# A mixture-of-experts FFN stage: layer norm and gate at the tile's start, two accumulator sets of four banks, chunks of six experts

### Which function is being tuned?

```python
weights, indices = _gate(xt, gate_w)          # softmax, 2 of 4 groups, top 4 of 16
c = zeros((T, 16)).at[arange(T)[:, None], indices].add(weights)
h1 = einsum('td,edi->tei', xt, w1)            # 16 experts, D = 1024, I = 512
h3 = einsum('td,edi->tei', xt, w3)
a = silu(h1) * h3
y = einsum('tei,eid,te->td', a, w2, c)
z = silu(xt @ ws1) * (xt @ ws3) @ ws2         # shared part: two more experts
x = x + (y + z)                               # xt = layernorm(x)
```

### Which lines change?

Layer norm, gate and broadcast of a tile's combine weights stand at the tile's start, and use the banks that the expert matmuls use (the layer norm is the shared helper `ln_tile`; the broadcasts rotate over banks 4 to 7). h1 has banks 0 to 3 and h3 banks 4 to 7, and their groups alternate. Chunks have 6 experts (3 a tile instead of 5), the down product has 8 banks, the experts' output buffer `asl` grows by half, and W2 has two buffers instead of four, the third and later experts of a chunk being loaded inside the down phase. The four transposes of the gate are in bf16 instead of f32, and VectorE instead of ScalarE copies them out.

```diff
-FFN_CHUNKS = ((0, 1, 2, 3), (4, 5, 6, 7), (8, 9, 10, 11), (12, 13, 14, 15),
-              (16, 17))
+FFN_CHUNKS = (tuple(range(0, 6)), tuple(range(6, 12)), tuple(range(12, 18)))
...
-            w2f = [sbp(f"w2f{i}", [128, 4 * D], BF16) for i in range(4)]
-            asl = sbp("asl", [128, 4 * 4 * 512], BF16)
+            asl = sbp("asl", [128, 6 * 4 * 512], BF16)
...
+            w2f = [sbp(f"w2f{i}", [128, 4 * D], BF16) for i in range(2)]
...
-            ln7(0)
-            gate7(0)
-            cbc7(range(NE))
             for tt in range(n5):
                 xn = xn2[tt % 2]
-                for ci, chunk in enumerate(FFN_CHUNKS):
+                ln_tile(x8, tt, lambda p: (xn[:, p * 512:(p + 1) * 512], xn,
+                                           ("p", p)), lns, "ln2")
+                gate(tt, xn)
+                for e in range(NE):
+                    pc = ps8[4 + e % 4]
+                    pe(lambda t, e=e, pc=pc: t.matmul(
+                        pc[:, :], c_sele[:, e * 128:(e + 1) * 128], gcfm[:, :],
+                        start=True, stop=True),
+                       r=[(c_sele, None)] + [(gcfm, ("t", j)) for j in range(4)],
+                       w=[(pc, None)])
+                    acte(lambda s, e=e, pc=pc: s.activation(
+                        call[:, e * 512:(e + 1) * 512], pc[:, :], AF.Identity),
+                        r=[(pc, None)], w=[(call, ("e", e))])
+                for chunk in FFN_CHUNKS:
                     ldst(w2f[0], ("w2", chunk[0]))
                     if len(chunk) > 1:
                         ldst(w2f[1], ("w2", chunk[1]))
-                    if len(chunk) > 2:
-                        ldst(w2f[2], ("w2", chunk[2]))
                     for ei, e in enumerate(chunk):
...
-                        acte(lambda s: s.activation(
-                            sil[:, 0:512], ps8[0][:, :], AF.Silu),
-                            r=[(ps8[0], None)], w=[(sil, ("i", 0))])
-                        for ib in range(4):
-                            hb = HB[ib][1]
                             for cb in range(PB):
-                                pe(lambda t, o=ps8[hb][:, :],
+                                pe(lambda t, o=ps8[4 + ib][:, :],
...
-                    for ei, e in enumerate(chunk):
-                        for db in range(7):
-                            ymms(db, ei, e)
-                        if ei == 0 and len(chunk) > 3:
-                            ldst(w2f[3], ("w2", chunk[3]))
-                    drain(0)
-                    for ei, e in enumerate(chunk):
-                        ymms(7, ei, e)
-                    for db in range(1, PB):
-                        drain(db)
-                    if tt + 1 < n5:
-                        if ci == 0:
-                            ln7(tt + 1)
-                        elif ci == 1:
-                            gate7(tt + 1)
-                        elif ci == 2:
-                            cbc7(range(0, 8))
-                        elif ci == 3:
-                            cbc7(range(8, NE))
+                    for ei, e in enumerate(chunk):
+                        wb2 = w2f[ei % 2]
+                        for db in range(PB):
+                            for ib in range(4):
+                                pe(lambda t, o=ps8[db][:, :],
+                                   l=wb2[:, ib * D + db * 128: ib * D + (db + 1) * 128],
...
+                        if ei + 2 < len(chunk):
+                            ldst(w2f[ei % 2], ("w2", chunk[ei + 2]))
+                    for db in range(PB):
...
```

More of the change, by code:

```diff
@@ L169, in build_nc @@
     dident = nc.dram_tensor("ident_b", [128, 128], BF16, kind="ExternalInput").ap()
-    didf = nc.dram_tensor("ident_f", [128, 128], F32, kind="ExternalInput").ap()
     dcv = nc.dram_tensor("cvals", [128, 8], F32, kind="ExternalInput").ap()
@@ L540, in ffn @@
                 nc.sbuf_tensor(_nm(n), s, dt))
+            lns = mk_ln_scratch(sbp)
             xn2 = [sbp(f"xn2_{i}", [128, PB * 512], BF16) for i in range(2)]
-            w2f = [sbp(f"w2f{i}", [128, 4 * D], BF16) for i in range(4)]
-            asl = sbp("asl", [128, 4 * 4 * 512], BF16)
+            asl = sbp("asl", [128, 6 * 4 * 512], BF16)
             sil = sbp("sil", [128, 4 * 512], BF16)
@@ L554, in ffn @@
             gr4 = sbp("gr4", [128, 4])
-            gctm = sbp("gctm", [128, 64])
+            gctm = sbp("gctm", [128, 64], BF16)
             gcfm = sbp("gcfm", [16, 512], BF16)
             c_sele = sbp("c_sele", [16, NE * 128], BF16)
-            c_idf = sbp("c_idf", [128, 128])
+            c_id = sbp("c_id", [128, 128], BF16)
             sq(lambda e: e.dma_start(c_sele[:, :], dsele), w=[(c_sele, None)])
-            sq(lambda e: e.dma_start(c_idf[:, :], didf), w=[(c_idf, None)])
-            l_stats = sbp("l_stats", [1, 1024])
@@ L562, in ffn @@
[L562 to L639, removed]
@@ L641, in gate7, with gate @@
-            def gate7(tt):
-                xn = xn2[tt % 2]
+            sq(lambda e: e.dma_start(c_id[:, :], dident), w=[(c_id, None)])
+            w2f = [sbp(f"w2f{i}", [128, 4 * D], BF16) for i in range(2)]
+            seq = [(t_, e_) for t_ in range(n5) for e_ in range(NEX)]
+            wbuf = lambda gi: (W0, W1)[gi % 2]
+            ldst(wbuf(0), ("w13", seq[0][1]))
+            tk.fence("pool")
+            def gate(tt, xn):
+                pg = ps8[4]
                 for tbl in range(4):
@@ L644, in gate7 @@
                     for cb in range(PB):
-                        pe(lambda t, o=B7[:, tbl * 16:(tbl + 1) * 16],
+                        pe(lambda t, o=pg[:, tbl * 16:(tbl + 1) * 16],
                            l=xn[:, cb * 512 + tbl * 128: cb * 512 + (tbl + 1) * 128],
@@ L649, in gate7 @@
                                o, l, r_, start=st, stop=sp, skip_group_check=True),
-                           r=[(xn, ("p", cb)), (gwS, None)], w=[(B7, None)],
+                           r=[(xn, ("p", cb)), (gwS, None)], w=[(pg, None)],
                            inc=(cb == PB - 1))
@@ L655, in gate7 @@
                 bc16 = lambda a: a.rearrange("p (t g) -> p t g", t=4)
-                bcg = lambda a: a.unsqueeze(2).broadcast_to((128, 4, 4))
-                dve(lambda v: v.tensor_copy(gL[:, :], B7[:, 0:64]),
-                    r=[(B7, None)], w=[(gL, None)])
+                dve(lambda v: v.tensor_copy(gL[:, :], pg[:, 0:64]),
+                    r=[(pg, None)], w=[(gL, None)])
                 dve(lambda v: v.reduce_max(gm4[:, 0:4], v3(gL[:, :]), axis=AX.X),
@@ L672, in gate7 @@
                     r=[(gE, None), (gr4, None)], w=[(gS, None)])
+                bcg = lambda a: a.unsqueeze(2).broadcast_to((128, 4, 4))
                 dve(lambda v: v.reduce_max(bc16(gma[:, :]), v16(gS[:, :]), axis=AX.X),
@@ L712, in gate7 @@
                     pe(lambda t, tbl=tbl: t.transpose(
[L713 to L716, removed]
+                        ps8[5][:, :].bitcast(BF16)[0:16, tbl * 128:(tbl + 1) * 128],
+                        gctm[:, tbl * 16:(tbl + 1) * 16], c_id[:, :]),
+                       r=[(gctm, None), (c_id, None)], w=[(ps8[5], None)])
@@ L717, in gate7 @@
+                    dve(lambda v, tbl=tbl: v.tensor_copy(
                         gcfm[:, tbl * 128:(tbl + 1) * 128],
[L718 to L722, removed]
-                    pe(lambda t, e=e: t.matmul(
-                        B7[:, :], c_sele[:, e * 128:(e + 1) * 128], gcfm[:, :],
-                        start=True, stop=True, skip_group_check=True),
-                       r=[(c_sele, None)] + [(gcfm, ("t", j)) for j in range(4)],
-                       w=[(B7, None)])
-                    acte(lambda s, e=e: s.activation(
-                        call[:, e * 512:(e + 1) * 512], B7[:, :], AF.Identity),
-                        r=[(B7, None)], w=[(call, ("e", e))])
@@ L732, in ffn @@
-            seq = [(t_, e_) for t_ in range(n5) for e_ in range(NEX)]
-            wbuf = lambda gi: (W0, W1)[gi % 2]
-            ldst(wbuf(0), ("w13", seq[0][1]))
-            tk.fence("pool")
-            HB = {0: (0, 4), 1: (1, 5), 2: (2, 6), 3: (3, 0)}
+                        ps8[5][:, :].bitcast(BF16)[0:16, tbl * 128:(tbl + 1) * 128]),
+                        r=[(ps8[5], None)], w=[(gcfm, ("t", tbl))])
             gi = 0
-            ln7(0)
-            gate7(0)
-            cbc7(range(NE))
@@ L773, in ffn @@
                                    r=[(wb, ("ld", 0)), (xn, ("p", cb))],
-                                   w=[(ps8[hb], None)], inc=(cb == PB - 1))
+                                   w=[(ps8[4 + ib], None)], inc=(cb == PB - 1))
                         if gi + 1 < len(seq):
@@ L777, in ffn @@
                         gi += 1
-                        for ib in range(1, 4):
+                        for ib in range(4):
                             acte(lambda s, ib=ib: s.activation(
@@ L782, in ffn @@
                                 r=[(ps8[ib], None)], w=[(sil, ("i", ib))])
-                        for ib in range(4):
```

(81 more changed lines are left out.)

### What did one profiled run look like?

How to read it: one execution, slowest core, us unless ns; L and a number is a source line. 1 busy time by engine, 2 the same in 40 slices (tenths; PEclk the granted TensorE clock), 3 DMA queues, 4 the chain that set the end, 5 groups by cost and what they waited for, 6 DMA issues and landing times.

```text
span 10789.9 us, 110191 instructions; the slowest of 8 cores (10755.5 to 10789.9 us)
## 1 busy us (share of the span) xinstructions
PE 8325.8 (77%) x38128; PEld 3703.6 (34%) x38128; DVE 3163.5 (29%) x5894; ACT 2200.9 (20%) x5615; POOL 310.1 (3%) x433
## 2 busy tenths in 40 slices
PE   5667788899534788989956678898994357889898
PEld 2222333334223333333422233333442243333343
DVE  3332222322433222222233332322224422222222
ACT  2232111111334211111112321111113342111110
POOL 0000000000022000000000000000001210000000
PEclk7677899999667799999966789999995678999999
DMA  2108833333101233323320023332330002333333
GB/s 63 32 14 178 200 133 127 131 117 143 46 1 32 83 120 131 125 113 137 137 79 16 1 102 117 125 133 113 139 124 7 1 16 102 118 135 123 121 137 141
DMA packets 98368, 1054.32 MB, mean 98 GB/s; under 512 B 11715, under 2 KB 12228, under 8 KB 12324
## 3 DMA queue, kind: packets, MB, share of 16 engines
q1 hardware_dynamic: 91350, 973.84, 23.6%
q0 software_dynamic: 6480, 73.44, 4.2%
HBM read 1030.48 MB, written 90.18 MB: 104 GB/s over the span
## 4 chain that ended last, share of the span: by engine, by line
PE 71%; DVE 13%; issue 5%; DMA 5%; ACT 5%; POOL 1%; DVEq 0%; SPq 0%; ACTq 0%; POOLq 0%
PE ps L813 18%; PE ps L757 18%; PE ps L771 17%; DMA W<-w 2%; DVE h3c L786 2%; PE ps L1037 1%; PE ps L521 1%; PE ps L289 1%; PE ps L383 1%; PE ps L945 1%; PE ps L932 1%; ACT call L728 1%; PE ps L723 1%; PE ps L389 1%; PE ps L460 1%
## 5 line engine op out<-in xcount | busy, mean ns | idle before, releaser
L757 PE MATMUL ps<-xn,W 128*128 128x512 bf16 x9216 | 2170.3, 396 | 369.6 <-DVE h3c L786 232.0
L813 PE MATMUL ps<-asl,w2f 128*128 128x512 bf16 x9216 | 2001.9, 379 | 84.6 <-DVE h3c L786 67.7
L771 PE MATMUL ps<-xn,W 128*128 128x512 bf16 x9216 | 2036.1, 379 | 0.0
L786 DVE TENSOR_TENSOR h3c<-ps,call 128x512 bf16<-128x512 f32 x1024 | 708.0, 691 | 2892.5 <-PE ps L771 2892.1
L757 PEld LDWEIGHTS ps<-xn,W 128*128 128x128 bf16 x9216 | 914.1, 101 | 1631.8 <-issue 688.1
L813 PEld LDWEIGHTS ps<-asl,w2f 128*128 128x128 bf16 x9216 | 896.1, 98 | 1190.5 <-issue 121.8
L771 PEld LDWEIGHTS ps<-xn,W 128*128 128x128 bf16 x9216 | 901.8, 98 | 1087.4
L822 DVE TENSOR_TENSOR x<-x,ps 128x512 f32<-128x512 f32 x640 | 439.8, 687 | 1612.5 <-PE ps L813 1612.4
L761 ACT ACTIVATE sil<-ps 128x512 bf16<-128x512 f32 x288 | 171.9, 597 | 3042.6 <-PE ps L757 3042.3
L779 ACT ACTIVATE sil<-ps 128x512 bf16<-128x512 f32 x864 | 515.3, 597 | 946.5 <-PE ps L757 946.1
L932 PE MATMUL ps<-mx_xk,W 128*128 128x256 bf16 x1024 | 178.8, 332 | 500.9 <-POOL mx_xk L881 500.9
(11 more groups left out here) (159 smaller groups left out, 5404.6 us busy)
## 6 DMA issues: line engine op xcount, KB each, us to landing
W<-sw SPq DMA_DIRECT2D x270, 2048.0 KB, 9.8
w2f<-sw SPq DMA_DIRECT2D x270, 1024.0 KB, 8.0
W<-w POOLq DMA_DIRECT2D x18, 2048.0 KB, 27.4
sw<-W SPq DMA_DIRECT2D x18, 2048.0 KB, 10.9
w2f<-w POOLq DMA_DIRECT2D x18, 1024.0 KB, 21.1
sw<-w2f SPq DMA_DIRECT2D x18, 1024.0 KB, 16.9
x<-x SPq DMA_DIRECT2D x16, 1024.0 KB, 29.9
sproj<-W SPq DMA_DIRECT2D x8, 2048.0 KB, 11.4
```

What stands on the lines that cost most here:

```text
L757: st=(cb == 0), sp=(cb == PB - 1): t.matmul(o, l, r_, start=st, stop=sp),
L771: st=(cb == 0), sp=(cb == PB - 1): t.matmul(o, l, r_, start=st, stop=sp),
L786: dve(lambda v, ib=ib, e=e, hb=hb: v.tensor_tensor(h3c[:, ib * 512:(ib + 1) * 512], ps8[hb][:, :], call[:, e * 512:(e + 1) * 512], OP.mult ...
L813: sp=(ei == len(chunk) - 1 and ib == 3): t.matmul(o, l, r_, start=st, stop=sp, skip_group_check=True),
```

### How fast was the old version?

| what | value |
|---|---|
| time, median of 3 runs | 10804.15 us (10785.68 to 12026.11) |
| profiled execution: its own time, its span | 10791.48 us, 10789.9 us |
| TensorE busy | 8325.8 us (77%) |
| matmuls of h1 (L757), 9216 | 2170.3 us busy, 369.6 us idle before them |
| matmuls of h3 (L771), 9216 | 2036.1 us busy |
| down matmuls (L813), 9216 | 2001.9 us busy, 84.6 us idle before them |
| broadcasts of combine weights (L723), 256 | 134.5 us busy, 194.2 us idle before them |
| copies of them out of PSUM (L728), ScalarE | 597 ns each |
| staged load of W1/W3 (2 MB), issue to landing | 9.8 us median |
| staged load of W2 (1 MB), issue to landing | 8.0 us median; in one tile 4.8 to 11.2 us |
| first load of W1/W3 and of W2, GpSimd's queue | 27.4 us and 21.1 us median |
| granted TensorE clock | 0.853 to 0.856 of full speed |

### Did it help?

The edit saved 4.7% of the run time.

Timed beside the kernel before, the changed kernel takes 0.9531 of its time (95% interval 0.9515 to 0.9547): 10,289 us against 10,782 us in the fastest runs, about 500 us less. The profiled execution took 10,289.04 us, with a span of 10,287.2 us.

What follows compares the result with a forecast made beforehand. TensorE was taken to bound the FFN stages. Twelve later tiles give 300 us, first tiles of later calls 105, the very first tile costs 65: 340, trimmed to 310, so 10,495 us, range 10,380 to 10,650.

Steps and rivals of the forecast that it cites:

- The wait at each expert's end goes, about 21 us a tile: Expert ends: TensorE's waits for VectorE to empty bank 0, and smaller ones, go; about 21 us a tile.
- Broadcasts fall from 22 to 8 us a tile with four banks: Tile start: a broadcast costs one ScalarE pass, 0.6 us, instead of 1.42 us; twelve of 16 are waited for.
- Layer norm, gate and recovery of the clock expose 61 us a tile: Tile start: 50 + 8 + 3 = 61 us stand alone, so a later tile takes 436 us instead of 461.
- The first tile loses 100 us to two down-weight buffers: Very first tile: loads can't run ahead of the down phase, experts 3 and 5 wait 14 us or more; +100 us.
- The first tile still gains 35 us, 21 by the freed bank and 14 by the broadcasts: Very first tile: 35 us come off the 100 us that its loads were put at.
- Slow loads in later tiles, a trim of 31 us: Later tiles: slow loads take part of the gain, so the sum of 340 us is trimmed to 310.
- The strongest way to the other side: Staged down weights take 8 us or more; each chunk loses 10 us, the first tile 300; about 10,980 us.
- The drains saved are hidden work: VectorE, FFN stages: the drains saved by the change are work that was mostly hidden; no size given.

### Why was the prediction right in direction and too small?

The main cause of the gain is the PSUM bank that the old interleaving had reserved. Because bank 7 was kept for the next tile's layer norm, gate and broadcasts, an expert's fourth h3 group used bank 0, the bank that the next expert fills first, and TensorE stood still until VectorE had emptied it. Put back alone into the changed kernel, this sharing cost 311 us (10,600 us), 87.4 us in every later FFN call; the same order of work with the group in bank 7 instead took 10,275.9 us. The second cause is also that bank: 16 broadcasts through one bank instead of four took 14.6 us more a tile, 58.5 us a call (10,520 us). Against both, moving layer norm, gate and broadcasts to the tile's front in the kernel before cost 31 us in a later call and 91 us in the first, so the balance was one-sided.

- **The wait at each expert's end goes, about 21 us a tile: the right mechanism, 5 us too small.** With chunks of six the shared bank costs 87.4 / 4 = 21.9 us a tile; the kernel before, with five chunks a tile and more stops, lost 26 us (401 us for the experts of a call's last tile, 375 after). A stop costs 1.21 us, of which the profile shows 1.06 us as idle. In the Trainium skill, "Perfetto Trace Analysis", section "Matmuls", it is said that independent groups should rotate through different PSUM banks, so that an engine empties one while the next group runs. The trace agrees: the wait is there with the group in bank 0 and gone with it in bank 7, in the same order.
- **Broadcasts fall from 22 to 8 us a tile with four banks: right.** Measured 21.8 us before, 7.7 us after, and 14.6 us a tile when one bank is put back.
- **Layer norm, gate and recovery of the clock expose 61 us a tile: 5 us too much.** The stretch is 54.0 us, and the clock's recovery 1 to 2 us on top. The estimate took the first call's 49.6 us for layer norm and gate, where 46.3 us were measured, and its slow first group (9.58 us) as 3 us in every tile. A later tile takes 429 us and not 436. The three later calls gave 142 us each where 35 + 3 x 25 = 110 were foreseen, 95 us in all, the largest miss of the sum: of the 32 us a call, some 24 lie in the three tiles that prepared the next one (33 us saved, not 25), 5 in the last tile's waits, and the rest in the opening broadcasts and rounding.
- **The first tile loses 100 us to two down-weight buffers: the step that failed.** Its premise was that experts 3 and 5 of a chunk wait 14 us or more for an f32 load. TensorE waited 22.5 us for such loads in all, 4.6 us at most (23 to 33 us in all on the eight cores). They landed in 10.7 us (median) and not in the 21.1 us of the kernel before; with four buffers and the short chunks put back the median was 22.0 us again. That run shortened call 1 by 39 us (33 us on the mean of the cores), so the whole cost of that part of the change is 39 us and not 100. How it divides into waiting and clock stays open: the slowest core took 532 us for the first tile's experts in two kernels with two buffers, once at a granted clock of 0.81 with 82 us of waits for weights, once at 0.88 with 123 us, and 501 us with four buffers, at 0.88 with 105 us.
- **The first tile still gains 35 us, 21 by the freed bank and 14 by the broadcasts: too much.** The broadcasts gave their 14 us. Sharing bank 0 again made call 1 66 us longer on the mean of the cores (51.6 us on the slowest), no more than its three later tiles account for: in the first tile the stops stood inside waits for weights. Call 1 as a whole gave 59 us, where 3 x 25 less 65, 10 us, were foreseen: 49 us more.
- **Slow loads in later tiles, a trim of 31 us: not needed.** The staged down weights land in 4.8 us (median over the span), inside the 7 us of one expert's down product, and chunks and buffers of before left later calls as they were (1692 us).
- **The strongest way to the other side**, loads of 8 us or more that 7 us of matmuls don't hide, failed on the same point: the 8.0 us were the median of the kernel before, and with two buffers the load took 4.8 us. Its time of 10,980 us doesn't come out of its own terms either: 45 chunks at 10 us and 300 us for the first tile, less the 440 us gained, give about 11,110 us.
- **The drains saved are hidden work: right.** With 40 drains a tile instead of 24 the later calls took the same time.

All terms had the right sign, and the broadcasts the right size. The span fell 503 us and not 309, outside the range, since nearly all the errors lay on one side: 95 us in the later calls, 49 in the first, the trim of 31, and 18 us outside the stretches of the FFN calls, which the sum had left out; 309 + 95 + 49 + 31 + 18 = 502. Half of the 18 us is the layer norm ahead of each call's first gate matmul, 23.0 us instead of 25.2; no run explains the rest.

### What carries over to other kernels?

Before a phase is interleaved with another, price what it reserves. Here interleaving hid 31 us in each call after the first; the PSUM bank kept aside for it made the main loop stop at every expert and forced the broadcasts through one bank, 146 us a call together. The order of the instructions limits what interleaving hides: TensorE took its matmuls in program order, and stood 10.31 us at the interleaved gate's transpose, waiting for VectorE, with the experts' matmuls behind it. And a landing time belongs to its traffic: the f32 down weights landed in 21.1 us with four buffers and in 10.7 us with two, so the median of one kernel is no price for the same load in another.

### What did the runs show of the hardware that was not expected?

- A stop of TensorE at full clock costs more than the idle time shown: 1.21 us from start to start against 1.06 us of idle, 72 times a call.
- The same 1 MB staged load landed in 8.0 us (median) in the kernel before, in 4.8 us in the changed one, and in 6.1 us in the changed one with chunks and four buffers of before; the f32 load in 21.1, 10.7 and 22.0 us.
- After 54 us with little matmul work the clock was full again after the first h1 group of 8 matmuls (2.83 us, then 1.89 us).
- The granted clock has paces between its two levels (1.2 and 2.4 GHz). In the changed kernel's first tile TensorE ran from 934 to 963 us without a gap at 0.81, a group of 8 matmuls every 2.10 us instead of every 1.73 us. Four of the eight cores show such stretches there, and none in the first tile of any other kernel of this document, with two down-weight buffers or with four. What brings them on is open.
